# Keys of 32 heads made ahead by Strassen's seven products of half blocks

## The edit

Keys leave the quarters. Ahead of the first quarter a stage goes over 16 pairs of heads; for each it makes two heads' keys for both halves of the tokens, a product of 2x2 blocks, by the scheme of Strassen in Winograd's form: four sums of weight blocks (GpSimd), four sums of context blocks (once, GpSimd), seven products of half the inner size (two steps of three matmuls each), and seven sums of the products (VectorE). The four results go to a new tensor in DRAM, and each quarter loads its keys from there, one quarter ahead, into one of two buffers. In the quarter the scores come first, then the products with the values, the queries of the next quarter, the values and the output. VectorE now transposes the probabilities by one instruction on all partitions and four for the blocks on the diagonal; ScalarE copies the other twelve blocks to their partitions. The casts of the values' weights move from ScalarE to VectorE.

```diff
+KP = XH // 2
+KEY_HALF = {"A11": 0, "A12": 1, "S2": 2, "S3": 3, "A22": 4, "S1": 5, "S4": 6}
...
+            def key_store(m, p):
+                sp.wait_ge(k_dv, joined(m, p))
+                sp.dma_start(keys[key_tile(p, int(m[1]) - 1, int(m[2]) - 1)], k_out[m]).then_inc(k_st[m], 16)
...
+            def next_key(g, q):
+
+                sp.wait_ge(xs_mm, 8 * g + q)
+                key_load(q + 1, keys[bass.ds(8 * g + q + 1, 1), :, :].rearrange("a p t -> (a p) t"))
...
+            def weight_sums(p):
...
+                nc.gpsimd.tensor_tensor(key_raw("S1", p), key_raw("A21", p), key_raw("A22", p), ALU.add)\
+                    .then_inc(ks_raw, 1)
...
+            def half_hi(name, p):
...
+                nc.scalar.activation(k_w[:, KEY_HALF[name], 0, :], key_raw(name, p), ACT.Copy).then_inc(kw_hi, 1)
...
+                    act.wait_ge(xb_rdy, c + 1)
+                    for i in range(P // SQ):
+                        for j in range(P // SQ):
+                            if i != j:
+                                ins = nc.scalar.copy(pt_b[j * SQ:(j + 1) * SQ, :, i * SQ:(i + 1) * SQ],
+                                                     turned_in[i * SQ:(i + 1) * SQ, j, :, :])
+                    ins.then_inc(xp_sb, 1)
...
+            def half_lo(name, p):
+                dve.wait_ge(kw_hi, made(name, p))
+                nc.vector.tensor_tensor(k_w[:, KEY_HALF[name], 1, :], key_raw(name, p),
+                                        k_w[:, KEY_HALF[name], 0, :].bitcast(F32), ALU.subtract).then_inc(kw_lo, 1)
...
+            def key_sum(m, p, dst, a, name):
+
+
+                dve.wait_ge(k_mm, made(name, p))
+                if m in k_st and p:
+                    dve.wait_ge(k_st[m], 16 * p)
+                nc.vector.tensor_tensor(dst, a, key_bank(name, p), ALU.add).then_inc(k_dv, 1)
...
                 dve.wait_ge(xs_norm, c + 1)
+                nc.vector.transpose(turned_in, scb.rearrange("p b (j k) -> p j b k", k=SQ)).then_inc(xb_rdy, 1)
+
+            def own_blocks():
+
                 for i in range(P // SQ):
-                    for j in range(P // SQ):
-                        ins = nc.vector.transpose(
-                            pt[j * SQ:(j + 1) * SQ, 0, :].rearrange("p (b q) -> p b q", b=HB)[:, :, i * SQ:(i + 1) * SQ],
-                            scb[i * SQ:(i + 1) * SQ, :, j * SQ:(j + 1) * SQ])
-                ins.then_inc(xp_sb, 1)
+                    t = slice(i * SQ, (i + 1) * SQ)
+                    ins = nc.vector.transpose(pt_b[t, :, t], scb[t, :, t])
+                ins.then_inc(xp_own, 1)
...
+            def key_product(name, p, src):
...
+                for kt in range(2):
+                    ins = three(KB[i % 6][:, :], lambda s: k_w[:, KEY_HALF[name], s, kt * P:(kt + 1) * P],
+                                lambda s: src(s, kt), kt == 0, kt == 1)
+                ins.then_inc(k_mm, 1)
...
+            def keys_of(p):
+                key_product("A11", p, quarter_of(0, 0))
+                key_product("A12", p, quarter_of(1, 0))
...
+                key_product("S2", p, sum_of("T2"))
...
+                key_product("S3", p, sum_of("T3"))
...
+                key_product("A22", p, sum_of("T4"))
...
+                key_product("S1", p, sum_of("T1"))
+                key_product("S4", p, quarter_of(1, 1))
...
+            def scores(g, q):
 
                 c = 8 * g + q
...
+                pe.wait_ge(kt_ld[q % 2], 64 * g + 16 * (q // 2 + 1))
+                pe.wait_ge(xq_sb, c + 1)
...
+                    ins = nc.tensor.matmul(SX[:, t], qt[:, t], ks[q % 2][:, t], start=True, stop=True)
+                ins.then_inc(xs_mm, 1)
```

More of the change, by code:

```diff
@@ L253, in _ @@
                 sp.dma_start(pb[:, h, :], pos_v(0, h)).then_inc(pb_ld[h], 16)
-            for j in range(PER_GROUP):
+            for j in range(GROUP):
+                load_static(G0 + j, xw["v"][j], D)
+            for half in range(2):
+                for j, (kt, n) in enumerate(((half, 0), (half, 1), (2 + half, 1), (2 + half, 0))):
+                    pos = CTX_POS + 4 * half + j
+                    if half:
+                        sp.wait_ge(t_raw, j + 1)
+                    else:
+                        sp.wait_ge(w_lo, pos - RING + 1)
+                    sp.dma_start(ring[:, slot_of(pos), :], ctx_t[kt * P:(kt + 1) * P, n * HALF:(n + 1) * HALF])\
+                        .then_inc(w_ld[slot_of(pos)], 16)
@@ new lines, in key_weights @@
+            def key_weights(p):
+                for u in range(2):
+                    pos = KEY_POS + 2 * p + u
+                    if p < 2:
+                        sp.wait_ge(t_raw, 5 + 2 * p + u)
+                    elif u == 0:
+                        sp.wait_ge(ks_raw, 4 * (p - 2) + 4)
+                        sp.wait_ge(kw_lo, made("A22", p - 2))
+                    sp.dma_start(ring[:, slot_of(pos), :], xk[2 * p + u]).then_inc(w_ld[slot_of(pos)], 16)
+            def key_store(m, p):
+                sp.wait_ge(k_dv, joined(m, p))
+                sp.dma_start(keys[key_tile(p, int(m[1]) - 1, int(m[2]) - 1)], k_out[m]).then_inc(k_st[m], 16)
@@ new lines, in key_load @@
+            def key_load(c, tile):
+                sp.dma_start(ks[c % 2][:], tile).then_inc(kt_ld[c % 2], 16)
+            key_weights(0)
+            key_weights(1)
+            for p in range(KP):
+                if p + 2 < KP:
+                    key_weights(p + 2)
+                else:
+                    sp.wait_ge(ks_raw, 4 * p + 4)
+                    sp.wait_ge(kw_lo, made("A22", p))
+                    for j in range(GROUP + 2 * (p + 2 - KP), GROUP + 2 * (p + 2 - KP) + 2):
+                        m, h, _, _ = group_item(j)
+                        sp.dma_start(ring[:, slot_of(G0 + j), :], xw[m][h]).then_inc(w_ld[slot_of(G0 + j)], 16)
+                if p == 2:
+                    sp.wait_ge(t_lo, 8)
+                    sp.wait_ge(k_st["C11"], 16)
+                    key_load(0, keys[0])
+                key_store("C11", p)
+                key_store("C21", p)
+                key_store("C22", p)
+                key_store("C12", p)
@@ L255, in _, with group_load @@
+            for m in k_st:
+                sp.wait_ge(k_st[m], 16 * KP)
+            key_load(1, keys[1])
+            for j in range(2 * GROUP, PER_GROUP):
                 m, h, _, _ = group_item(j)
                 load_static(G0 + j, xw[m][h], D)
-            with sp.Fori(0, GROUPS - 1) as g:
[L260 to L264, removed]
-                        sp.dma_start(pb[:, h, :], pos_v((g + 1) * GROUP, h)).then_inc(pb_ld[h], 16)
[L266 to L269, removed]
+            def group_load(g, j):
+                m, h, _, _ = group_item(j)
+                pos = G0 + PER_GROUP + j
+                sp.wait_ge(w_lo, PER_GROUP * g + pos - RING + 1)
+                src = xw[m][bass.ds((g + 1) * GROUP + h, 1), :, :].rearrange("a p c -> (a p) c")
+                sp.dma_start(ring[:, slot_of(pos), :], src).then_inc(w_ld[slot_of(pos)], 16)
@@ L271, in _ @@
+            for q in range(1, 7):
+                next_key(GROUPS - 1, q)
             for b in range(B):
@@ L336, in _, with raw_sums @@
                             .then_inc(w_lo, 1)
-            pool.wait_ge(mask_rdy, 1)
-            pool.wait_ge(projb_add, B)
-            bias_mask((0, 0), 0)
+            def raw_sums(half):
+                at = CTX_POS + 4 * half
+                b11, b12, b22, b21 = (ring[:, slot_of(at + j), :] for j in range(4))
+                t1, t2, t3_, t4_ = (kc_raw[half][m] for m in ("T1", "T2", "T3", "T4"))
+                for j in range(3):
+                    pool.wait_ge(w_ld[slot_of(at + j)], 16 * ((at + j) // RING + 1))
+                if half == 0:
+                    pool.wait_ge(s_mm, ITEMS)
+                    pool.wait_ge(any_rdy, 1)
+                    pool.wait_ge(mask_rdy, 1)
+                else:
+                    pool.wait_ge(pv_mm, ITEMS)
+                nc.gpsimd.tensor_tensor(t1, b12, b11, ALU.subtract).then_inc(t_raw, 1)
+                nc.gpsimd.tensor_tensor(t3_, b22, b12, ALU.subtract).then_inc(t_raw, 1)
+                pool.wait_ge(t_raw, 4 * half + 1)
+                nc.gpsimd.tensor_tensor(t2, b22, t1, ALU.subtract).then_inc(t_raw, 1)
+                pool.wait_ge(w_ld[slot_of(at + 3)], 16 * ((at + 3) // RING + 1))
+                pool.wait_ge(t_raw, 4 * half + 3)
+                nc.gpsimd.tensor_tensor(t4_, b21, t2, ALU.subtract).then_inc(t_raw, 1)
@@ L348, in _, with group @@
                 residual(b)
-            pool.wait_ge(xn_rdy, 2 * B)
-            bias_mask((1, 0), 1)
-            def group(g, first, last):
+            pool.wait_ge(mask_rdy, 1)
+            pool.wait_ge(projb_add, B)
+            bias_mask((0, 0), 0)
+            for p in range(2, KP):
+                weight_sums(p)
+                if p == 5:
+                    for b in range(HB, B):
+                        residual(b)
+                if p == 8:
+                    pool.wait_ge(xn_rdy, 2 * B)
```

(257 more changed lines are left out.)

268 lines of the change are left out of this document (177 added, 91 removed).

## The program it belongs to

```python
def _L0_xattn_ref(hidden_states, key_value_states, attention_mask, position_bias, ln_weight, w_q, w_k, w_v, w_out):
    x = _rmsnorm(hidden_states, ln_weight)            # (8, 128, 512)
    h_q = (x @ w_q.T).reshape(b, lq, H, DH)           # H = 32, DH = 128
    h_k = (key_value_states @ w_k.T).reshape(b, lk, H, DH)
    h_v = (key_value_states @ w_v.T).reshape(b, lk, H, DH)
    score = jnp.einsum('bqhd,bkhd->bhqk', h_q, h_k) + position_bias[None]
    score = jnp.where(m, score, -jnp.inf)
    score = jnp.where(m, jax.nn.softmax(score, axis=-1), 0.0)
    attn = jnp.einsum('bhqk,bkhd->bqhd', score, h_v).reshape(b, lq, H * DH)
    return hidden_states + attn @ w_out.T
```

## Where the time went without the edit

| | us |
|---|---|
| median of three runs | 1048.1 (1047.31 to 1048.24) |
| the profiled execution's own time | 1047.7 |
| span of the profile | 1045.9 |
| TensorE busy | 1021.5 (98%) |
| VectorE busy | 781.6 (75%) |
| ScalarE busy | 394.6 (38%) |
| GpSimd busy | 157.5 (15%) |

### Its profile

How to read it: one execution, slowest core, us unless ns; L and a number is a source line. 1 busy time by engine, 2 the same in 40 slices (tenths; PEclk the granted TensorE clock), 3 DMA queues, 4 the chain that set the end, 5 groups by cost and what they waited for, 6 DMA issues and landing times.

```text
span 1045.9 us, 16743 instructions
## 1 busy us (share of the span) xinstructions
PE 1021.5 (98%) x5468; PEld 856.3 (82%) x5468; DVE 781.6 (75%) x2684; ACT 394.6 (38%) x1179; POOL 157.5 (15%) x137
## 2 busy tenths in 40 slices
PE   8998998989999999999999999999999999999998
PEld 7877776778888888888888888888888888888886
DVE  7338788887887688768876887688678858885456
ACT  3137776544333433333333333333333334333331
POOL 2614413422000110000000000000000000000100
PEclk9999999989999999999999999999999999999999
DMA  7101201111120112011101120112012101200002
GB/s 258 61 21 41 62 1 42 41 43 62 59 75 17 46 56 61 10 45 55 60 13 43 55 60 13 43 55 60 13 43 57 58 13 58 59 12 1 2 1 81
DMA packets 33002, 48.42 MB, mean 46 GB/s; under 512 B 5056, under 2 KB 12224, under 8 KB 32960
## 3 DMA queue, kind: packets, MB, share of 16 engines
q1 hardware_dynamic: 30096, 46.67, 14.3%
q10 hardware_dynamic: 2864, 1.22, 0.5%
HBM read 45.78 MB, written 2.10 MB: 46 GB/s over the span
## 4 chain that ended last, share of the span: by engine, by line
PE 91%; DVE 5%; ACT 2%; issue 1%; DMA 0%; SPq 0%; DVEq 0%
PE bank L1019 24%; PE bank L1021 24%; PE bank L1020 24%; PE bank L1240 6%; PE bank L1229 5%; PE bank L1113 2%; PE bank L1152 1%; ACT sc L474 1%; PE bank L1122 1%; PE bank L1289 1%; PE bank L1303 1%; PE bank L1027 1%; DVE pt L880 0%; DVE r_x L661 0%; PE bank L1403 0%
## 5 line engine op out<-in xcount | busy, mean ns | idle before, releaser
L880 DVE STREAM_TRANSPOSE pt<-sc 32x128 f32<-32x128 f32 x960 | 290.6, 303 | 14.3
L311 POOL TENSOR_TENSOR bm<-maskb,pb 128x512 f32<-128x512 bf16 x64 | 75.0, 1171 | 715.6 <-DVE nmx L861 691.4
L524 ACT COPY qt<-bank 128x512 f32<-128x512 f32 x64 | 37.6, 588 | 281.6 <-PE bank L1021 281.6
L545 ACT ACTIVATE sc<-sc,nmx 128x128 f32<-128x128 f32 x256 | 99.8, 391 | 65.2 <-DVE nmx L861 65.2
L852 DVE TENSOR_TENSOR r_o<-bank,r_o 128x512 fp32r<-128x512 f32 x64 | 44.2, 691 | 102.9 <-ACT r_o L536 102.0
L1019 PE MATMUL bank<-r_q,r_c 128*128 128x512 f32 x256 | 105.1, 411 | 0.0
L1019 PE MATMUL bank<-r_x,r_a 128*128 128x512 f32 x256 | 99.8, 390 | 1.5 <-ACT vals L445 0.8
L1019 PE MATMUL bank<-r_q,r_o 128*128 128x512 f32 x256 | 100.7, 393 | 0.0
L1021 PE MATMUL bank<-r_q,r_c 128*128 128x512 f32 x256 | 100.3, 392 | 0.0
L1020 PE MATMUL bank<-r_q,r_c 128*128 128x512 f32 x256 | 100.2, 391 | 0.0
L1019 PE MATMUL bank<-r_c,r_a 128*128 128x512 f32 x256 | 99.9, 390 | 0.0
(11 more groups left out here) (177 smaller groups left out, 1956.7 us busy)
## 6 DMA issues: line engine op xcount, KB each, us to landing
ring<-in_xv SPq DMA_DIRECT2D x32, 256.0 KB, 2.7
ring<-in_xq SPq DMA_DIRECT2D x32, 256.0 KB, 2.9
ring<-in_xk SPq DMA_DIRECT2D x32, 256.0 KB, 2.7
ring<-in_xo SPq DMA_DIRECT2D x32, 256.0 KB, 2.9
ring<-in_ctx_t SPq DMA_DIRECT2D x8, 256.0 KB, 2.8
pb<-in_pos SPq DMA_DIRECT2D x32, 64.0 KB, 2.3
out_x<-acc SPq DMA_DIRECT2D x8, 256.0 KB, 2.0
vals<-in_conv_w SPq DMA_DIRECT2D x2, 768.0 KB, 9.4
```

The lines of the kernel that those rows point to most:

```text
L311: nc.gpsimd.tensor_tensor(bm[:, q % 2, :, :], maskb[:, HB * n:HB * n + HB, :], pb[:, h, :].unsqueeze(1).broadcast_to((P, HB, P)), ALU.add)\
L524: nc.scalar.copy(qt[:], J0[:, :]).then_inc(xq_sb, 1)
L545: nc.scalar.activation(t, t, ACT.Exp, scale=-1.0, bias=nmx[:, 0, b:b + 1], accum_out=sums[:, 0, b:b + 1]).then_inc(xs_exp, 1)
L880: ins = nc.vector.transpose(pt[j * SQ:(j + 1) * SQ, 0, :].rearrange("p (b q) -> p b q", b=HB)[:, :, i * SQ:(i + 1) * SQ], scb[i * SQ:(i + ...
```

## Forecast, written ahead of the run

TensorE was taken to bound the kernel where the change acts: 1048.1 - 21.8 (fewer products) + 2 (small waits) + 3 (start, not hidden) + 3 (last heads) = 1034.3 us; predicted 1034 us, between 1027 and 1045.

## Timing with the edit

The edit cost 1.2% of the run time.

The changed kernel takes 1061.1 us (1058.8 to 1062.1) against 1047.7 us for the kernel before on the same chip: the ratio is 1.0125, with a 95% interval of 1.0107 to 1.0142. It is slower by 13 us, where 1034 us were forecast.

A forecast was written before the change was run, and what follows sets the result against it.

The forecast's parts named there:

- The saving: Key products on TensorE: 672 in the new stage for the loop's 768, 96 fewer at 0.227 us, worth 21.8 us.
- a forecast of about 10.1: Length of a quarter of the head loop without its key products: from 12.8 to about 10.1 us.
- The feared end: Twelve ScalarE copies at 0.55 us outlast each quarter by about 0.8 us; 60 quarters pay 48 us, about 1075 us.
- its main estimate: Chain from scores to transposed probabilities: copies at 0.3 us each, about 8 us in all, 2 us to spare.
- not hidden, 3 us: At the start: sums needed before the first products, and first-quarter probabilities without an earlier quarter's products as cover, 3 us.
- The term for the last heads, 3 us: Last heads lose the key products as filling; TensorE was busy 42.6 of the last 46 us; 3 us added.
- The term for small waits in the loop, 2 us: Quarters where VectorE also splits weights or adds outputs: small waits, 2 us in all.
- VectorE slowed by GpSimd: In the key stage, a slowdown that could add to the slower ending of about 1075 us; no size of its own.

## Review

### Why the prediction was wrong

The main cause: the change saves about 20 us of products on TensorE and pays more than that in idle time at a few single places, where a piece of work was put ahead of something that TensorE soon needs. TensorE's idle time rose from 24.4 to 56.9 us, while its busy time fell by 19.4 us. Three such pieces were moved: GpSimd's sums of context blocks behind a chain of small VectorE operations, four loads of weights two quarters later, and a norm on ScalarE one pair of heads later. With products, sums and DRAM traffic unchanged, the kernel then took 1043.2 us in place of 1061.1 us, and was faster than before by 0.42% (0.29% to 0.55%) instead of slower by 1.25%. The forecast was 1034 us.

Point by point:

- The saving was right. The prediction put 96 products fewer at 0.227 us each, 21.8 us. With an eighth product put back (and the three pieces moved) the kernel took 19.5 us more, uncertain by about 2 us, and TensorE's waits of 2.8 us for VectorE's key sums vanished. The quarter became 9.96 us, against a forecast of about 10.1.
- The feared end was wrong. The prediction named the twelve copies on ScalarE, at 0.55 us each, as the strongest way to a slower kernel. They took 0.30 us each, as in its main estimate, though none of its rows showed a copy of that size; and the steady loop stayed 99% busy. (By its own price, 48 us on top of 1034 us, that end would have been 1082 us, and not the 1075 us it gave.) The kernel became slower by another way.
- The step that failed is the term "not hidden, 3 us" for the start of the key stage and of the quarters. It priced the sums ahead of the first products and the first quarter's probabilities. The order in which the new work stands on each engine and in the DMA queue had no price at all there, and no reason was given why it should be harmless. What stood in its place:
  - 10.0 us at the end of the self-attention. GpSimd's sums of the context ran beside a chain of small VectorE operations of 128x4, which the last products of the self-attention wait behind. An operation of 0.16 us took 1.2 us, about one GpSimd sum long, and the chain 15.2 us where it had taken 5.2. With the sums held back until the chain was done, the operations took 0.16 us again and the wait 0.7 us. The Trainium skill, "SBUF — State Buffer", section "Who interferes with whom", states that the two engines share a pair of SBUF ports, that this pair is an exclusive lock, and that a VectorE instruction with two inputs in SBUF contends with a GpSimd instruction that reads SBUF. The trace agrees, 1.2 us for 0.16 us; a copy and operations by a scalar in the chain were held up as well (1.19 to 1.22 us). Moving the sums saved only 2.3 us of the whole, which is not clear of noise, because they then met VectorE's splits (1.78 us for 0.68) and the first key product waited 6.1 us. Some of this price belongs to the sums themselves.
  - 7.1 us in the first group of quarters, and some 1.7 us of slow clock behind it. The loads of weights and keys are issued from one queue in order; four loads of weights took 11.0 us there, waiting for ring buffers that the splits of earlier weights freed late, and the keys of the fourth quarter waited behind them. With those four loads issued two quarters later the kernel took 9.8 us less, with the same traffic.
  - 5.8 us at the fourth pair of heads. ScalarE came to a norm whose input VectorE makes only behind the sums of the third pair; it stood there for 10.5 us, and the copy that empties a bank of TensorE stood behind it. With the norm one pair later the kernel took 5.9 us less. This wait stands in place of one of 5.0 us that the same norm caused before, so against the kernel before it is little of the loss.
  - 4.9 us in four waits at the first two quarters (0.8 to 1.7 us each), where the forecast's 3 us belong. They were only read from the trace.
- The term for the last heads, 3 us, was too small, though its mechanism was right. From the scores of the first of the last four quarters to the end it is 68.1 us before and 68.7 us after, with 36 products, 8.2 us, fewer. With 36 idle products put back there (and the three pieces moved) the time rose by 3.5 us, so about 4.7 us of the saving in the last heads was filling that nothing replaced. The rest wasn't isolated.
- The term for small waits in the loop, 2 us, measured 6.5 us: in the quarter after VectorE adds a group's outputs to the rows (2.48 us), TensorE waits 0.85 to 0.99 us for the low part of the head's output, once in each group of eight quarters but the last, where the end adds to it. This too is read from the trace and no run took it away. Whether the casts that the change moved to VectorE have a part in it was not tested.
- VectorE slowed by GpSimd was named in the prediction, but for the key stage. There it hardly mattered once the stage ran, since TensorE set its pace. It struck ahead of it.

### What to carry to other kernels

When work moves into a stage of its own, price the seams and not only the stage: for each engine and each DMA queue, ask what stands directly behind the new work in order, and whether something that TensorE needs soon is there. Products that a change removes save little where they filled a wait (3.5 of 8.2 us in the last heads here), so don't count them in full at the start and the end of a loop. And before sums are given to an idle GpSimd, look whether VectorE has a chain of tiny operations in the same stretch: here each of them could cost as much as a whole sum.

### What the runs showed of the hardware

- Beside GpSimd's sums of 128x512 (1.26 to 1.30 us) VectorE's operations of 128x4 took 1.2 us instead of 0.16, and beside its sums of 128x256 (0.72 us) 0.57 to 0.65 us. VectorE's 128x512 operations with both inputs in SBUF took up to 1.78 us instead of 0.68, and the sums then 1.73 us. Key sums with one input in PSUM stayed at 0.67 to 0.69 us throughout the key stage.
- A wait costs more than its length. In the changed kernel, after TensorE had stood for 5.83 us, the granted clock of 240 to 260 us was 0.83, and the next products started 0.427 us apart, the spacing of its lower level (1.2 GHz), until 254.4 us; then 0.227 us again (2.4 GHz). The thirteen steps from 249.15 to 254.78 us took 5.63 us, where at 0.227 us they take 2.95: some 2.7 us on top of the wait:

```profile
249.15 0.77 PE L1359 MATMUL bank<-r_c,r_a 128*128 128x512 f32 x1 [5.83 <-ACT qt L719]
249.72 0.63 PE L1360 MATMUL bank<-r_c,r_a 128*128 128x512 f32 x1
250.15 0.63 PE L1361 MATMUL bank<-r_c,r_a 128*128 128x512 f32 x1
...
254.78 0.39 PE L1360 MATMUL bank<-r_c,r_a 128*128 128x512 f32 x1
255.01 0.39 PE L1361 MATMUL bank<-r_c,r_a 128*128 128x512 f32 x1
```

- One transpose of 128x512 took 0.71 us where sixteen of 32x128 had taken 5.05 us, and a ScalarE copy of 32x128 to other partitions 0.30 us.
